# A byte mask loaded to seven partitions instead of 128, its largest spread by a product of ones

## The chip, the cores and the metric

The kernel runs on the 8 cores of one Trainium2 chip, each with its own two of the 16 sequences (batches) and no traffic between cores. The metric is the time on the device in microseconds of the slowest core. A core has TensorE (PE), VectorE (DVE), ScalarE (ACT), GpSimd (POOL) and SyncE (SP); SP and POOL issue the DMAs, which 16 DMA engines of the core carry out.

## The reference

One layer: cross-attention of 100 tokens to 361 keys with 16 query heads and 4 key and value heads, an ALiBi term and a mask over the keys, then a feed-forward layer whose weights are quantised to three values in groups of 64.

```python
Q = (layernorm(x) @ Wq) / sqrt(32);  K = ctx @ Wk;  V = ctx @ Wv
scores = Q K^T + slope * (key index - query index)
scores = where(mask[:, None, None, None, :], scores, finfo.min)   # mask: 16 x 361 bytes
x = x + softmax(scores) V @ Wo
w_hat = ternary_quant(w_gate_up), ternary_quant(w_proj)            # mean |w| of 64 as scale
gate, up = split(layernorm(x) @ w_hat_gu^T);  h = silu(gate) * up
x = x + rms_norm(h) @ w_hat_p^T
```

## The kernel before

Each core does everything for its two batches b = 0, 1. The order of each engine is written out by hand, and semaphores join them.

**Loads at the start.** SP issues, in this order: the two batches of `x`, `block64`, `ident`, the mask, `wk_s`, the transposed context of batch 0 (`ctx_s`, 722 KB), `wq_s` (1 MB), two small tables of seven rows (`kaux_s`, `kcol_s`), `wv_s`, and then, once the context of batch 0 has landed (line 211), that of batch 1. POOL issues the feed-forward weights in blocks of two units (`fetch`, line 273, `w_ffn`, 512 KB each): block 0 at once, blocks 1 to 3 after the layer norm's `rstd_of`, later ones behind waits for the attention's small transfers.

**The mask** is one row of 2 x 361 bytes per core. Line 203 loads it to all 128 partitions of `mask8` with a source that repeats (`to_broadcast`). VectorE turns it into floats (`mask_float`, line 532) and takes each batch's largest (`mask_some`, line 536, into `some`): 1 where a batch keeps any key, 0 where it keeps none. `some` goes into the key factors of the seven auxiliary partitions 96 to 102 (`key_factors`, line 542, with `kcol_s`; `key_rows`, line 551, with `kaux_s` and the mask itself), and, over all 128 partitions, as the scale by which the keys are taken out of PSUM (`k_high` on ScalarE, line 375; `k_low` on VectorE, line 563). So the mask is used on seven partitions, its largest on all.

**The front of the engines.** TensorE: the scale of weight unit 0 (`quant_to(1)`, line 730), the two `turn`s that transpose the normalised `x` (line 711), the scale of unit 1, `keys(0)` (line 718, waits for `wk_s` and the context), the query product in four parts (line 738, waits for `wq_s`; the scale of unit 2 stands in its middle), unit 3, `values(0)`, `keys(1)`. VectorE: layer norm, `mask_float`, `mask_some`, the quantisation of units 0 and 1, `key_factors`, `key_rows`, `k_low(0)`, unit 2, the low halves of the queries. ScalarE: `Abs` of units 0 and 1 (line 356), scales (line 365), `turned`, `k_high(0)`, `Abs` of units 2 and 3, the scale of unit 2, the queries.

**Then** SP writes keys and queries to DRAM and reads them back stacked (`write_k`, `write_q`, `read_k`, `read_q`, lines 217 to 238), so that `rows` (line 750) can form the scores whose maxima VectorE takes (line 595). `rows` of batch 1 wait for the last of these reads. Behind follow the exponentials, the attention, the output projection and the feed-forward layer, with the quantisation of the remaining weight units in between; the DMA engines add the quantised correction to the weights (line 280).

Of the kernel before, what the change touches and what calls it, by code (L numbers as in the profile page):

```python
# [6 lines left out]
F32 = mybir.dt.float32  # L7
# [10 lines left out]
P = 128  # L18
# [64 lines left out]
def xattn_ffn(nc, x, ctxT, mask, wq, wk, wv, wo, w_all, qaux, kaux, kcol, ident_h, block_h, out):  # L83
    with ExitStack() as ctx:
        def sb(name, shape, dt):
            return ctx.enter_context(nc.sbuf_tensor(name, shape, dt))
# [24 lines left out]
        ctx_s = sb("ctx_s", [P, B, KC, SK], F32)  # L111
        mask8 = sb("mask8", [P, B, SK], U8)
        some = sb("some", [P, B], F32)
        kaux_s = sb("kaux_s", [P, SK], F32)
        kcol_s = sb("kcol_s", [P, 3], F32)
        factor = sb("factor", [P, B, 2], F32)
# [48 lines left out]
        def many(names):  # L165
            return [sem(n) for n in names.split()]

        ident_ld, block_ld, mask_ld, kaux_ld, kcol_ld, set_done = many(
            "ident_ld block_ld mask_ld kaux_ld kcol_ld set_done")
        mask_f, some_done, factor_done, mterm_done, krow_done = many(  # L170
            "mask_f some_done factor_done mterm_done krow_done")
        stats_done, aggr_done, eps_added, rstd_done, z_done, zt_ps, z1_done, zh_done, zl_done = many(
            "stats_done aggr_done eps_added rstd_done z_done zt_ps z1_done zh_done zl_done")
        q_ps, qh_done, ql_done, k_ps, kh_done, kl_done, v_ps, v_done = many(
# [22 lines left out]
        @block.sync  # L197
        def _(sp):
            for b in range(B):
                sp.dma_start(xs[0:SQ, b, :], x[b]).then_inc(x_ld[b], 16)  # L200
            sp.dma_start(block64[:, :], block_h).then_inc(block_ld, 16)
            sp.dma_start(ident[:, :], ident_h).then_inc(ident_ld, 16)
            sp.dma_start(mask8[:, :, :].rearrange("p b s -> p (b s)"), mask.to_broadcast([P, B * SK])
                         ).then_inc(mask_ld, 16)
            sp.dma_start(wk_s[:, :, :], wk).then_inc(wk_ld, 16)
            sp.dma_start(ctx_s[:, 0, :, :], ctxT[0]).then_inc(ctx_ld[0], 16)
            sp.dma_start(wq_s[:, :, :], wq).then_inc(wq_ld, 16)
            sp.dma_start(kaux_s[ROW_AUX:ROWS, :], kaux).then_inc(kaux_ld, 16)
            sp.dma_start(kcol_s[ROW_AUX:ROWS, :], kcol).then_inc(kcol_ld, 16)
            sp.dma_start(wv_s[:, :, :], wv).then_inc(wv_ld, 16)  # L210
            sp.wait_ge(ctx_ld[0], 16)
            sp.dma_start(ctx_s[:, 1, :, :], ctxT[1]).then_inc(ctx_ld[1], 16)
            for b in range(B):
                sp.dma_start(qst[ROW_AUX:ROW_MAX, b, :, :].rearrange("p g c -> p (g c)"), qaux
                             ).then_inc(qaux_ld[b], 16)

            def write_k(b):

                sp.wait_ge(kl_done, b + 1)
                sp.dma_start(k_dram[b], kstage[:, b, :, :]).then_inc(k_wr[b], 16)  # L220

            def write_q(b):

                sp.wait_ge(ql_done, b + 1)
                sp.dma_start(q_dram[b], qstage[:, b, :, :]).then_inc(q_wr[b], 16)

            def stack(dst, src, b, halves, rd):
                for r, half in enumerate(halves):
                    sp.dma_start(dst[r * DH:(r + 1) * DH, b, :, :],  # L229
                                 src[b].rearrange("(g d) h c -> h d g c", g=G)[half]).then_inc(rd[b], 16)  # L230

            def read_k(b):
                sp.wait_ge(k_wr[b], 16)
                stack(kst, k_dram, b, (0, 0, 1), k_rd)

            def read_q(b):
                sp.wait_ge(q_wr[b], 16)
                stack(qst, q_dram, b, (0, 1, 0), q_rd)

            def key_rows(b):  # L240
                sp.wait_ge(krow_done, b + 1)
                sp.dma_start(kst[ROW_AUX:ROWS, b, :, :],  # L242
                             krow[ROW_AUX:ROWS, b:b + 1, :].to_broadcast([AUX, G, SK])).then_inc(krow_ld[b], 16)

            write_k(0)
            write_q(0)
            write_q(1)
            for b in range(B):
                key_rows(b)
            read_k(0)  # L250
            read_q(0)
            write_k(1)
            read_q(1)
            read_k(1)
            sp.dma_start(wo_s[:, :, :], wo).then_inc(wo_ld, 16)

            for b in range(B):

                for half, done in ((0, mh_done), (1, ml_done)):
                    sp.wait_ge(done, b + 1)  # L260
                    sp.dma_start(qst[ROW_MAX + half:ROW_MAX + half + 1, b, :, :], mrow[:, b, half, :]
                                 ).then_inc(m_rd[b], 16)

            for b in range(B):
                sp.wait_ge(y_done, b + 1)
                sp.dma_start(out[b], xs[0:SQ, b, :]).then_inc(y_st[b], 16)
            for b in range(B):
                sp.wait_ge(y_st[b], 16)
# [77 lines left out]
        def _(act):  # L346
# [27 lines left out]

            def k_high(b):
                act.wait_ge(k_ps, b + 1)
                act.wait_ge(some_done, 1)
                A(kstage[:, b, 0, :], ps[:, 6 - 2 * b, 0:SK], ACT.Copy, scale=some[:, b:b + 1]).then_inc(kh_done, 1)

            def values(b):  # L380
                act.wait_ge(v_ps, b + 1)
# [82 lines left out]
        def _(dve):  # L464
# [28 lines left out]
            def quant_to(end):  # L493

                for u in range(at[0], end):
                    scale, d = qs[:, u % RING, :], qd[:, u % RING, :]
                    if u < NU:
                        dve.wait_ge(scale_done, u + 1)
                        V.tensor_scalar(scale, scale, SCALE_MIN, None, ALU.max).then_inc(guard_done, 1)  # L499
                    signed(u - 1)  # L500
                    if u < NU:
                        dve.wait_ge(guard_done, u + 1)
                        if u >= RING:
                            added(u - RING)
                        V.tensor_tensor(d, qa[:, u % RING, :], scale, ALU.is_gt).then_inc(above_done, 1)  # L505
                    less(u - 1)
                    if u < NU:
                        dve.wait_ge(above_done, u + 1)
                        V.tensor_tensor(d, d, scale, ALU.mult).then_inc(kept_done, 1)  # L509
                    ready(u - 1)  # L510
                at[0] = max(at[0], end)
# [19 lines left out]

            def mask_float():
                dve.wait_ge(mask_ld, 16)
                V.tensor_copy(maskf[:, :, :], mask8[:, :, :]).then_inc(mask_f, 1)

            def mask_some():
                dve.wait_ge(mask_f, 1)
                V.tensor_reduce(some[:, :], maskf[:, :, :], AX.X, ALU.max).then_inc(some_done, 1)

            aux = slice(ROW_AUX, ROWS)  # L540

            def key_factors():
                dve.wait_ge(some_done, 1)
                dve.wait_ge(kcol_ld, 16)
                for b in range(B):
                    V.tensor_scalar(factor[aux, b, 0:1], some[aux, b:b + 1], kcol_s[aux, 0:1], kcol_s[aux, 1:2],
                                    ALU.mult, ALU.add).then_inc(factor_done, 1)
                    V.tensor_scalar(factor[aux, b, 1:2], some[aux, b:b + 1], kcol_s[aux, 2:3], None, ALU.mult
                                    ).then_inc(factor_done, 1)
# [12 lines left out]

            def k_low(b):
                dve.wait_ge(kh_done, b + 1)
                V.scalar_tensor_tensor(out=kstage[:, b, 1, :], in0=ps[:, 6 - 2 * b, 0:SK], scalar=some[:, b:b + 1],
                                       in1=kstage[:, b, 0, :], op0=ALU.mult, op1=ALU.subtract).then_inc(kl_done, 1)

            for step in (statistics, aggregate, z_of):
# [3 lines left out]
            mask_some()  # L572
            quant_to(1)
            quant_to(DVE_AT["k0"])
            key_factors()
            key_rows()
            k_low(0)
# [110 lines left out]
        def _(pe):  # L688
# [22 lines left out]
            def turn(k, bank):  # L711
                pe.wait_ge(z_done, k + 1)
                for kk in range(KC):
                    last = nc.tensor.transpose(ps[:, bank, kk * P:kk * P + SQ],
                                               zrow[0:SQ, k % B, kk * P:(kk + 1) * P], ident[0:SQ, 0:SQ])
                last.then_inc(zt_ps, 1)
# [6 lines left out]
            def values(b):  # L723
                for t, n in enumerate(KEYS):
                    last = product(ps[0:n, 7 - 2 * b, t * P:(t + 1) * P],
                                   [(ctx_s[:, b, k, t * P:t * P + n], wv_s[:, k, :]) for k in range(KC)])
                last.then_inc(v_ps, 1)
# [2 lines left out]
            quant_to(1)  # L730
            for b in range(B):
                turn(b, 4 + b)
            quant_to(PE_AT["k0"])
            pe.wait_ge(wk_ld, 16)
            keys(0)
# [6 lines left out]
                    quant_to(PE_AT["qq"])  # L742
            quant_to(PE_AT["q"])
            pe.wait_ge(wv_ld, 16)
            values(0)
            keys(1)
            quant_to(PE_AT["k1"])
# [244 lines left out]
```

## Time and profile before

| | us |
|---|---|
| median of 3 runs (lowest to highest) | 150.19 (149.71 to 150.69) |
| the profiled execution | 150.65 |
| its span, slowest core (core 1) | 148.8 |
| spans of all cores | 144.1 to 148.8 |
| busy on core 1: TensorE / VectorE / ScalarE / GpSimd | 113.2 / 108.6 / 78.6 / 38.7 |
| the chain that ended last, by engine | PE 41%, DMA 29%, DVE 11%, SP's queue 8%, ACT 4% |

The span runs from the first to the last instruction of a core; the time of the execution has some more around it. Busy times are sums over the whole span, and no engine is busy all through. In the rows below a number in square brackets after an instruction is the idle time of its engine just before it, and what ended it; L203 is line 203 of the kernel; SPq is the instruction by which SP issues a DMA. Times in a timeline are microseconds from the start of that core's span.

### The profile page before, as it was taken

How to read it: one execution, taken by the hardware profiler on the slowest of the kernel's cores; microseconds unless marked ns; L12 is line 12 of the kernel's file. 1: busy time of each engine (PE TensorE's matmuls, PEld its weight loads, DVE VectorE, ACT ScalarE, POOL GpSimd, SP SyncE). 2: the span in 40 equal slices, each digit the busy share in tenths (PEclk: the TensorE clock that was granted, in tenths of full speed). 3: DMA queues.
4: the chain of work that ended last, by engine and by line, in shares of the span. 5: the costliest groups of instructions: out<-in, count | busy, mean ns of one | idle time of the engine just before them, and what ended most of it. 6: DMA issues, size and time to landing. Idle time of an engine off the chain costs nothing.

```text
span 148.8 us, 2072 instructions; the slowest of 8 cores (144.1 to 148.8 us)
## 1 busy us (share of the span) xinstructions
PE 113.2 (76%) x738; PEld 69.2 (47%) x738; DVE 108.6 (73%) x205; ACT 78.6 (53%) x122; POOL 38.7 (26%) x55
## 2 busy tenths in 40 slices
PE   0001969999197788898779899649969999999980
PEld 0000528988043333222221434127949788778740
DVE  0512676893678677997299787959996999999640
ACT  3004815566445645775694345549898895542200
POOL 3360000000010106049443412412224444242020
PEclk9999999999757655559986999955999999999999
DMA  3948999954669766929999999610744675776003
GB/s 94 153 67 256 270 229 261 220 172 73 178 99 232 235 126 77 174 35 119 196 207 207 207 209 205 109 31 3 123 82 71 118 128 97 125 123 114 0 0 110
DMA packets 11592, 20.58 MB, mean 138 GB/s; under 512 B 1381, under 2 KB 4516, under 8 KB 11326
## 3 DMA queue, kind: packets, MB, share of 16 engines
q0 software_dynamic: 7296, 13.29, 53.7%
q1 hardware_dynamic: 4286, 7.16, 16.8%
q8 instruction: 6, 0.10, 0.3%
q14 instruction: 4, 0.03, 0.1%
HBM read 18.49 MB, written 1.19 MB: 132 GB/s over the span
## 4 chain that ended last, share of the span: by engine, by line
PE 41%; DMA 29%; DVE 11%; SPq 8%; ACT 4%; issue 3%; POOL 1%; ACTq 0%; DVEq 0%
PE ps L708 18%; DMA wq_s<-in_wq 12%; PE ps L912 9%; DMA qst<-mrow 5%; DMA w_ffn<-qd 5%; DMA kst<-k_dram 4%; PE ps L701 4%; PE ps L802 4%; DMA k_dram<-kstage 3%; SPq L229 2%; ACT qs L365 2%; SPq L242 2%; PE ps L769 2%; DVE qd L505 1%; DVE mx L595 1%
## 5 line engine op out<-in xcount | busy, mean ns | idle before, releaser
L356 ACT ACTIVATE qa<-w_ffn 128x1024 bf16<-128x1024 bf16 x24 | 25.1, 1053 | 17.2 <-DMA w_ffn<-in_w_all 17.2
L365 ACT ACTIVATE qs<-ps 128x1024 bf16<-128x1024 f32 x24 | 24.5, 1022 | 14.2 <-PE ps L701 13.9
L701 PE MATMUL ps<-qa,block 128*128 128x512 bf16 x48 | 17.9, 461 | 18.3 <-ACT qa L356 14.2
L280 POOL DMA_DIRECT2D w_ffn<-qd x22 | 21.0, 1052 | 26.6 <-DVE qd L481 26.4
L274 POOL DMA_DIRECT2D w_ffn<-in_w_all x12 | 11.5, 963 | 51.9 <-DMA qst<-q_dram 30.9
L708 PE MATMUL ps<-ctx_s,w_ffn 128*128 128x200 f16 x256 | 24.6, 257 | 0.0
L708 PEld LDWEIGHTS ps<-ctx_s,w_ffn 128*128 128x128 bf16 x256 | 23.3, 102 | 2.4 <-issue 0.5
L505 DVE TENSOR_TENSOR qd<-qa,qs 128x1024 bf16<-128x1024 bf16 x24 | 16.4, 683 | 4.2 <-DMA w_ffn<-qd 4.1
L595 DVE TENSOR_REDUCE mx<-ps 100x2 f32<-100x722 f32 x16 | 13.9, 903 | 5.2 <-PE ps L769 5.0
L509 DVE TENSOR_TENSOR qd<-qd,qs 128x1024 bf16<-128x1024 bf16 x24 | 16.4, 682 | 0.0
L481 DVE TENSOR_TENSOR qd<-qd,w_ffn 128x1024 bf16<-128x1024 bf16 x24 | 16.4, 681 | 0.0
L473 DVE SCALAR_TENSOR_TENSOR qd<-w_ffn,qd 128x512 uint32<-128x512 uint32 x24 | 16.3, 681 | 0.0
L701 PEld LDWEIGHTS ps<-qa,block 128*128 128x128 bf16 x48 | 4.3, 106 | 25.6 <-issue 22.1
L769 PE MATMUL ps<-kst,qst 101*100 101x361 f16 x32 | 11.2, 483 | 5.5 <-DMA qst<-q_dram 3.1
L912 PE MATMUL ps<-w_ffn,big 128*100 128x512 bf16 x64 | 14.8, 379 | 0.0
L390 ACT ACTIVATE big<-ps 128x400 f32<-128x400 f32 (+1 forms) x24 | 11.0, 501 | 6.8 <-PE ps L790 6.6
L499 DVE TENSOR_SCALAR qs<-qs 128x1024 bf16<-128x1024 bf16 x24 | 10.0, 418 | 3.4 <-ACT qs L365 3.4
L790 PE MATMUL ps<-qst,kst 103*128 103x400 f16 (+1 forms) x24 | 9.5, 446 | 2.3 <-ACT big L390 1.9
L769 PEld LDWEIGHTS ps<-kst,qst 101*100 101x100 f16 x32 | 5.4, 186 | 10.6 <-DMA qst<-q_dram 3.3
L912 PEld LDWEIGHTS ps<-w_ffn,big 128*100 128x100 bf16 x64 | 7.8, 125 | 5.1
L441 ACT ACTIVATE ctx_s<-ps 128x200 f32<-128x200 f32 x16 | 5.0, 336 | 6.1 <-PE ps L708 6.0
L334 POOL DMA_DIRECT2D ctx_s<-ctx_s x6 | 5.1, 843 | 10.8 <-ACT ctx_s L451 10.8
(67 smaller groups left out, 128.9 us busy)
## 6 DMA issues: line engine op xcount, KB each, us to landing
w_ffn<-in_w_all POOLq DMA_DIRECT2D x12, 512.0 KB, 11.6
w_ffn<-qd POOLq DMA_DIRECT2D x22, 256.0 KB, 7.0
ctx_s<-in_ctxT SPq DMA_DIRECT2D x2, 722.0 KB, 12.8
ctx_s<-ctx_s POOLq DMA_DIRECT2D x6, 200.0 KB, 3.1
wq_s<-in_wq SPq DMA_DIRECT2D x1, 1024.0 KB, 17.7
wo_s<-in_wo SPq DMA_DIRECT2D x1, 1024.0 KB, 7.9
qst<-q_dram SPq DMA_DIRECT2D x6, 100.0 KB, 4.1
kst<-k_dram SPq DMA_DIRECT2D x6, 90.2 KB, 4.5
```

The source lines that it names most:

```text
L280: pool.dma_start(w_ffn[:, u, :], qd[:, u % RING, :], accum_op=ALU.add).then_inc(w_acc[u % RING], 16)
L356: A(qa[:, u % RING, :], w_ffn[:, u, :], ACT.Abs, scale=2.0).then_inc(abs_done, 1)
L365: A(qs[:, u % RING, :], ps_scale, ACT.Copy).then_inc(scale_done, 1)
L473: V.scalar_tensor_tensor(out=d, in0=w_ffn[:, u, :].bitcast(U32), scalar=SIGNS, in1=d, op0=ALU.bitwise_and, op1=ALU.bitwise_or).then_inc(si ...
L481: V.tensor_tensor(d, d, w_ffn[:, u, :], ALU.subtract).then_inc(less_done, 1)
L505: V.tensor_tensor(d, qa[:, u % RING, :], scale, ALU.is_gt).then_inc(above_done, 1)
L509: V.tensor_tensor(d, d, scale, ALU.mult).then_inc(kept_done, 1)
L595: V.tensor_reduce(mx[0:SQ, b, 2 * n:2 * n + 2], ps[0:SQ, bank:bank + 2, 0:SK], AX.X, ALU.max, negate=True).then_inc(max_done, 1)
L701: last = nc.tensor.matmul(ps[:, e, :], block64[:, :], qa[:, u % RING, e * 512:(e + 1) * 512], start=True, stop=True)
L708: last = nc.tensor.matmul(dst, left, right, start=(i == 0), stop=(i == len(pairs) - 1))
L769: last = nc.tensor.matmul(ps[0:SQ, bank + head % 2, 0:SK], qst[0:ROW_MAX, b, g, a * SQ:(a + 1) * SQ], kst[0:ROW_MAX, b, g, :], start=True, ...
L912: last = nc.tensor.matmul(ps[0:SQ, 6 + b, :], h[:, 2 * j + mm, b * SQ:(b + 1) * SQ], w_ffn[:, proj_unit(j), mm * D:(mm + 1) * D], start=(j ...
```

## The change

The mask is loaded to the seven auxiliary partitions only. VectorE's float copy and maximum run on these seven. A new product on TensorE, after the `turn`s, multiplies a row of ones (one partition, 128 columns) with the row of the two largest values, so that all 128 partitions of PSUM bank 7 hold them; VectorE copies them to `some_all` behind the quantisation of units 0 and 1. `k_high` and `k_low` scale by `some_all`; `k_high` waits for that copy, and so does TensorE before `values(0)`, which writes the same bank. The order of the other instructions and the tables stay as they were.

```diff
-            sp.dma_start(mask8[:, :, :].rearrange("p b s -> p (b s)"), mask.to_broadcast([P, B * SK])
+            sp.dma_start(mask8[ROW_AUX:ROWS, :, :].rearrange("p b s -> p (b s)"), mask.to_broadcast([AUX, B * SK])
                          ).then_inc(mask_ld, 16)
...
             def k_high(b):
                 act.wait_ge(k_ps, b + 1)
-                act.wait_ge(some_done, 1)
-                A(kstage[:, b, 0, :], ps[:, 6 - 2 * b, 0:SK], ACT.Copy, scale=some[:, b:b + 1]).then_inc(kh_done, 1)
+                act.wait_ge(spread_done, 1)
+                A(kstage[:, b, 0, :], ps[:, 6 - 2 * b, 0:SK], ACT.Copy, scale=some_all[:, b:b + 1]).then_inc(kh_done, 1)
...
             def mask_float():
                 dve.wait_ge(mask_ld, 16)
-                V.tensor_copy(maskf[:, :, :], mask8[:, :, :]).then_inc(mask_f, 1)
+                V.tensor_copy(maskf[aux, :, :], mask8[aux, :, :]).then_inc(mask_f, 1)
 
             def mask_some():
                 dve.wait_ge(mask_f, 1)
-                V.tensor_reduce(some[:, :], maskf[:, :, :], AX.X, ALU.max).then_inc(some_done, 1)
+                V.tensor_reduce(some[aux, :], maskf[aux, :, :], AX.X, ALU.max).then_inc(some_done, 1)
+
+            def some_everywhere():
+                dve.wait_ge(some_ps, 1)
+                V.tensor_copy(some_all[:, :], ps[:, 7, 0:B]).then_inc(spread_done, 1)
...
-                V.scalar_tensor_tensor(out=kstage[:, b, 1, :], in0=ps[:, 6 - 2 * b, 0:SK], scalar=some[:, b:b + 1],
+                V.scalar_tensor_tensor(out=kstage[:, b, 1, :], in0=ps[:, 6 - 2 * b, 0:SK], scalar=some_all[:, b:b + 1],
...
             quant_to(DVE_AT["k0"])
+            some_everywhere()
             key_factors()
...
                 turn(b, 4 + b)
+            pe.wait_ge(some_done, 1)
+            pe.wait_ge(set_done, 2)
+            nc.tensor.matmul(ps[:, 7, 0:B], onesf[ROW_AUX:ROW_AUX + 1, :], some[ROW_AUX:ROW_AUX + 1, :],
+                             start=True, stop=True).then_inc(some_ps, 1)
             quant_to(PE_AT["k0"])
...
             pe.wait_ge(wv_ld, 16)
+            pe.wait_ge(spread_done, 1)
             values(0)
```

## Rows read from the trace of the kernel before

**Rows 1.** Cores view: span and mean granted TensorE clock of five cores.
```profile
core 0: 144.9 us, clock 0.918
core 1: 148.8 us, clock 0.885
core 2: 147.7 us, clock 0.908
core 3: 144.1 us, clock 0.916
...
core 7: 145.4 us, clock 0.894
```

**Rows 2.** Chain of waits in time order, core 1: start us, us, what.
```profile
4.91 17.69 DMA wq_s<-in_wq
...
22.64 2.97 PE ps L708 x16
...
49.43 0.63 PE ps L769 x2
```

**Rows 3.** Chain of waits, first rows of the second batch: cores 0, 7.
```profile
44.82 0.49 PE ps L769 x2
...
45.57 0.82 PE ps L769 x2
```

**Rows 4.** Timeline, first query products: cores 7, 0, 2, 5 in turn.
```profile
19.55 2.97 PE L708 MATMUL ps<-z1T,wq_s 128*128 128x200 f32 x16 [1.75 <-DMA wq_s<-in_wq]
...
20.41 2.97 PE L708 MATMUL ps<-z1T,wq_s 128*128 128x200 f32 x16 [0.19 <-DMA wq_s<-in_wq]
...
22.37 2.97 PE L708 MATMUL ps<-z1T,wq_s 128*128 128x200 f32 x16 [0.18 <-DMA wq_s<-in_wq]
...
22.93 2.97 PE L708 MATMUL ps<-z1T,wq_s 128*128 128x200 f32 x16 [1.94 <-DMA wq_s<-in_wq]
```

**Rows 5.** DMA view, 8 to 12 us of cores 1, 0; 12 to 14 likewise.
```profile
DMA packets 247, 0.35 MB, mean 87 GB/s; under 512 B 27, under 2 KB 133, under 8 KB 247
...
DMA packets 360, 1.15 MB, mean 288 GB/s; under 512 B 43, under 2 KB 90, under 8 KB 328
...
DMA packets 153, 0.54 MB, mean 268 GB/s; under 512 B 15, under 2 KB 26, under 8 KB 152
...
DMA packets 127, 0.59 MB, mean 295 GB/s; under 512 B 7, under 2 KB 10, under 8 KB 85
```

**Rows 6.** Windows view, core 1: busy by engine, clock, DMA share, GB/s.
```profile
9.00:11.00 2.00, 0.00 (x0) 0.00 (x0) 0.00 (x0) 0.00 (x0) 0.87 (x2) 1.00 0.41 53
```

**Rows 7.** DMA view, issues by line, core 1: KB each, us to landing.
```profile
mask<-in_mask SPq DMA_DIRECT2D x1, 90.2 KB, 11.4
```

**Rows 8.** Timeline of the front, core 1: start us, us, engine, line, operation.
```profile
13.96 0.54 DVE L534 CAST big<-mask 128x722 f32<-128x722 uint8 x1 [5.70 <-DMA mask<-in_mask]
...
14.53 0.91 DVE L538 TENSOR_REDUCE some<-big 128x2 f32<-128x722 f32 x1
...
15.05 1.54 PE L714 MATMUL ps<-ident,zrow 100*128 100x100 f32 x8
...
16.46 1.01 PE L701 MATMUL ps<-qa,block 128*128 128x512 bf16 x2
...
17.47 3.38 PE L708 MATMUL ps<-ctx_s,wk_s 128*128 128x361 f32 x8
...
23.44 0.28 DVE L546 TENSOR_SCALAR factor<-some,kcol_s 7x1 f32<-7x1 f32 x1 [2.04 <-DMA kcol_s<-in_kcol]
...
23.85 2.00 ACT L356 ACTIVATE qa<-w_ffn 128x1024 bf16<-128x1024 bf16 x2 [2.39 <-DMA w_ffn<-in_w_all]
```

**Rows 9.** Timeline, the mask taken by VectorE: cores 7 and 5.
```profile
10.95 0.54 DVE L534 CAST big<-mask 128x722 f32<-128x722 uint8 x1 [2.73 <-DMA mask<-in_mask]
...
14.12 0.54 DVE L534 CAST big<-mask 128x722 f32<-128x722 uint8 x1 [6.13 <-DMA mask<-in_mask]
```

**Rows 10.** Timeline, a small copy from PSUM, core 1.
```profile
50.91 0.24 DVE L600 COPY mc<-ps 16x100 f32<-16x100 f32 x1
```

**Rows 11.** Timeline, `Abs` of the second weight block, core 7.
```profile
21.11 2.00 ACT L356 ACTIVATE qa<-w_ffn 128x1024 bf16<-128x1024 bf16 x2 [2.70 <-DMA w_ffn<-in_w_all]
```

More of the change, by code:

```diff
@@ L113, in xattn_ffn @@
         some = sb("some", [P, B], F32)
+        some_all = sb("some_all", [P, B], F32)
         kaux_s = sb("kaux_s", [P, SK], F32)
@@ L169, in xattn_ffn @@
             "ident_ld block_ld mask_ld kaux_ld kcol_ld set_done")
-        mask_f, some_done, factor_done, mterm_done, krow_done = many(
-            "mask_f some_done factor_done mterm_done krow_done")
+        mask_f, some_done, some_ps, spread_done, factor_done, mterm_done, krow_done = many(
+            "mask_f some_done some_ps spread_done factor_done mterm_done krow_done")
         stats_done, aggr_done, eps_added, rstd_done, z_done, zt_ps, z1_done, zh_done, zl_done = many(
```

## The prediction

> **What bounds the kernel now.** I read the cores first, then the chain of waits of the slowest core, then the DMA figures of its front, and last the same front on other cores.
>
> The eight spans fall into two groups. Cores 0, 3, 4 and 7 need 144.1 to 145.4 us, cores 1, 2, 5 and 6 need 147.7 to 148.8 us; the ends of both groups and core 0 stand in [rows 1]. The time is that of the slowest core, here core 1.
>
> Its chain of waits begins with loads: `wq_s`, issued at 4.91 us, takes 17.69 us to land, the query product starts at 22.64 us on it, and the first matmul of the second batch's `rows` starts at 49.43 us [rows 2]. What lies behind that point is the same on every core: 148.8 - 49.43 = 99.4 us on core 1, 144.9 - 44.82 = 100.1 on core 0, 145.4 - 45.57 = 99.8 on core 7 [rows 1, 2, 3]. So a core's span is settled by its first 50 us, and these by the landing of the first loads: the query product starts at 19.55 us (core 7) to 20.41 (core 0) on the four short cores, and at 22.37 (core 2) to 22.93 (core 5) on the four long ones, core 1 among them at 22.64 [rows 2, 4]. A difference of about 2.7 us there comes out as one of about 3 us at the end. Later work does not hide it.
>
> Where do the long cores lose it? Between 8 and 12 us core 1 moves 0.35 MB at 87 GB/s, core 0 in the same 4 us 1.15 MB at 288 GB/s; from 12 to 14 us they are nearly alike, 268 and 295 GB/s [rows 5]. Core 1's engines are not busy in the hole either: from 9 to 11 us their share is 0.41 at 53 GB/s [rows 6]. And the hole is made of small rows: of core 1's 247 packets between 8 and 12 us, 133 - 27 = 106 have 512 to 2047 bytes [rows 5]. Of the loads issued by then only two have rows of that size, the identity (512 bytes) and the mask (722 bytes, line 203). The mask is a load in which 128 partitions each read the same 722 bytes; it lands 11.4 us after its issue though it is 90.2 KB [rows 7]. VectorE takes it at 13.96 us on core 1 and 14.12 on core 5, but at 10.95 on core 7 [rows 8, 9]. That is 3.0 to 3.2 us, the size of the difference at the query product.
>
> SP's loads stand in one queue: `wk_s`, `ctx_s`, `wq_s`, `kaux_s`, `kcol_s` were issued behind the mask. That a load waits for those ahead of it is seen at `kcol_s`, 84 bytes: VectorE still waits for it until 23.44 us, after `wq_s` has landed [rows 8].
>
> **The change part by part.** All sums are against the profiled execution: span 148.8 us, time 150.65, so 1.85 us lie around the span. Its time is 0.46 us above the median of the runs shown, 150.19; I take 0.46 off at the end.
>
> *The load, 128 rows to 7.* 121 of 128 rows, 87 KB, leave the queue ahead of `wk_s`, `ctx_s` and `wq_s`. No row shows a mask of seven rows, so I bound it. By bytes alone, 87 KB cost 0.3 us at core 0's 288 GB/s and 1.0 us at core 1's 87 GB/s [rows 5]. By the hole, a long core becomes like a short one: core 1's query product moves from 22.64 us to the middle of 19.55 and 20.41, 19.98, which is 2.7 us; and the short cores carry the mask too, so a little more is possible: 1.0 us if the wait of core 7's VectorE for its mask, 2.73 us, went by a good third [rows 2, 4, 9]. So the gain lies between 0.3 and 3.7 us. I take 2.7 for the hole, nearest to the rows of the same load on the short cores, and 0.3 for the bytes that these also lose: 3.0 us.
>
> The Trainium skill, DMA: Bandwidth & Descriptors, section "Anatomy of one DMA", fits a DMA (there one issued from GpSimd; the mask's is SP's) as about 2.0 us plus its bytes at 436 GB/s. An estimate by that page, 87 KB over 436 GB/s, takes only 0.2 us off, and the sum would be 150.0 us. The trace does not bear it out for this load, which needed 11.4 us [rows 7], but the page's rule is the third rival below, priced there from rows.
>
> *Mask to float and the maximum* on 7 partitions instead of 128: the same 722 elements a partition, so the same 0.54 and 0.91 us [rows 8], only started earlier. VectorE waits 5.70 us for the mask now [rows 8]; it gets to the first quantised unit no later.
>
> *The product of ones* (new, on TensorE after the second `turn`). The nearest row is that of a `turn`: 1.54 us for eight transposes of 100 columns, 0.19 each [rows 8]; the product has two columns, so 0 to 0.2 us, and up to 0.5 with the hand-over. It waits for the maximum. If the mask lands as on core 7, the maximum is there at 10.95 + 1.45 = 12.4 us, while the `turn`s on core 1 end at 15.05 + 1.54 = 16.59 us [rows 8, 9]; even with the mask of now it is there at 15.4. Behind it on TensorE stand unit 1 of the quantisation, `keys(0)` and the query product. On core 1, `keys(0)` ends at 20.85 us and the engine then idles for `wq_s` until 22.64 [rows 2, 8], so 0.2 us are covered; on core 0 the idle time left ahead of the query product is 0.19 us [rows 4], so there all of 0.2 just fits and of 0.5 some 0.3 show. I take 0.2 us on the path.
>
> *The copy of the spread maximum* (new, on VectorE, behind units 0 and 1). Nearest row: a copy out of PSUM of 16x100, 0.24 us [rows 10]. On VectorE it precedes `key_factors`, which waits 2.04 us for `kcol_s` [rows 8], so it is covered. ScalarE's `k_high(0)` now waits for it, and behind that the next two `Abs`, which wait 2.39 us for weights on core 1 and 2.70 on core 7 [rows 8, 11]. Nothing on the path; with that cover gone it would be 0.24 us plus what `k_high` starts later.
>
> *The wait ahead of `values(0)`* comes long after the copy: nothing. The read of `some_all` instead of `some` by `k_high` and `k_low` costs the same.
>
> Late next is the second weight block, whose `Abs` starts at 23.85 us on core 1 and 21.11 on core 7 [rows 8, 11]: it shares the engines with SP's queue, so it comes earlier with it, but not by more than to core 7's place, which my 19.98 + 0.3 allows for.
>
> Sum for core 1: 148.8 - 3.0 + 0.2 = 146.0 us. The short cores stay at or under core 7's 145.4, so the slowest is still about 146.0. With 1.85 around it, 147.85; less 0.46, 147.4 us.
>
> **The rivals.**
> - *Two cores only trade places.* If what core 0 moves so fast between 8 and 12 us is what core 1 leaves it, both get the mean, 0.75 MB; core 1 gains 0.40 MB, at 268 GB/s 1.5 us: 148.8 - 1.5 = 147.3, time 148.7. Core 0 would be late by the same 1.5, 146.4, still shorter. For it: the two are complementary in time. Against it: together they move 375 GB/s from 8 to 12 us but 563 from 12 to 14 [rows 5], so there is room. The Trainium skill, HBM Reference, "Specifications (TRN2)", says that two cores share one memory domain of about 716 GB/s, by which either could have about 358. The rows show less than that in both stretches, so by that page the sharing is no bound here.
> - *The gain is greater:* the short cores' own mask phase goes too, 3.7 instead of 3.0 us, and the slowest is a core like 7: 144.8 span, 146.2 us.
> - *It doesn't do what it says:* the long cores' hole is no matter of the mask but of other traffic at that time; then only the bytes count, 0.3 to 1.0 us, say 0.5: 149.7 us. For it: core 0 has the same mask and no such hole. Against: the hole is filled with the mask's row size, and ends where the mask lands.
> - *Slower:* the small load comes as late as the other seven-row load, `kcol_s`, at 23.44 us. Then the maximum is there at 24.9, the product at 25.4, unit 1 (1.01) and `keys(0)` (3.38) follow [rows 8], and the query product starts at 29.8, 7.2 us later than now: about 157 us. It decides only once the mask lands after 22.64 - 3.38 - 1.01 - 0.5 - 1.45 = 16.3 us. Against it: the load keeps its place ahead of `wk_s`, and lands by 13.96 even with 128 rows.
>
> **How the numbers follow.** Forecast 0.62; trade 0.14; greater gain 0.07; bytes only 0.12; slower 0.05. About 1% is what a measurement of this kernel can tell from no change; 1% under the median is 148.7 us. Faster by more: the forecast, the greater gain and half of the trade, 0.76. Within 1%: the rest of the trade and bytes only, 0.19. Slower 0.05. The forecast's own range is 146.2 to 148.6. For 8 in 10 the range reaches down below the greater gain, to 145.4, and up to bytes only, 149.7.
>
> **What would show it.** On cores 1, 2, 5 and 6: the hole between 8 and 12 us filled, the mask taken by VectorE before 11 us, `wq_s` landed near 20, `rows` of the second batch near 46.5, and the remaining 99 to 100 us unchanged. The short cores move by under 1 us. TensorE's new product waits for nothing, and `k_high(0)` is later than VectorE's copy by no more than a hand-over. I am wrong if the hole stays with the mask's rows gone, if core 0 or 7 becomes slower than now by as much as core 1 gains, or if `Abs` of the second weight block stays near 23.85 us while `wq_s` comes earlier.

## The result, and the profile after

The changed kernel takes 153.72 us (four executions, 153.25 to 154.93) beside 150.06 us for the kernel before: ratio 1.025, 95% interval 1.018 to 1.032. It is slower, though not clearly by more than 2%. The ratios leave out some executions in which a core is long because its clock fell, so beside them stand medians of all executions and counts of those whose slowest span is 150.5 us or more, and only executions with a core at a mean clock under 0.86 are left out of the counts.

The cores of the profiled execution (153.25 us), to be laid beside [rows 1]:

```profile
core 0: 146.9 us, clock 0.897
core 1: 144.0 us, clock 0.906
core 2: 142.4 us, clock 0.905
core 3: 148.6 us, clock 0.886
core 4: 145.1 us, clock 0.886
core 5: 151.5 us, clock 0.869
core 6: 142.5 us, clock 0.896
core 7: 148.2 us, clock 0.889
```

The mean of the eight spans is 146.1 us; it was 146.5. What got worse is the slowest core, and the time goes by that one. In each pair of neighbours (0 and 1, 2 and 3, ...) one core is again long and one short, as before, though which one differs between executions.

**The front went as forecast.** Timelines after: the mask on core 5, the query product on cores 2 and 7 (the earliest and the latest; the row of core 7 ends where its view was cut off), then copy and `k_high(0)` on core 1.

```profile
10.75 0.53 DVE L535 CAST big<-mask 7x722 f32<-7x722 uint8 x1 [2.62 <-DMA mask<-in_mask]
11.32 0.90 DVE L539 TENSOR_REDUCE some<-big 7x2 f32<-7x722 f32 x1
...
17.83 2.87 PE L714 MATMUL ps<-z1T,wq_s 128*128 128x200 f32 x16
...
20.14 2.19 PE L714 MATMUL ps<-z1T,wq_s 128*128 128x200 f32 x12
...
19.96 0.15 DVE L543 COPY some_all<-ps 128x2 f32<-128x2 f32 x1
20.21 0.57 ACT L379 ACTIVATE kstage<-ps,some_all 128x361 f16<-128x361 f32 x1 [3.04 <-DVE some_all L543]
```

Core 5 takes its mask at 10.75 us, where it had taken it at 14.12 [rows 9]. No core starts its query product later than 20.14 us; the long ones had started at 22.37 to 22.93 [rows 4].

**Further back the gain is gone.** The chain of waits of core 5, first before (span 148.4 us), then after; only the transfers and a few steps between are shown.

```profile
4.16 18.73 DMA wq_s<-in_wq
...
37.38 4.96 DMA k_dram<-kstage
...
43.17 6.11 DMA kst<-k_dram
49.37 0.83 PE ps L769 x2
...
52.21 3.22 DMA qst<-mrow
```
```profile
4.25 15.55 DMA wq_s<-in_wq
...
33.51 4.31 DMA k_dram<-kstage
...
38.79 7.08 DMA kst<-k_dram
...
45.97 0.57 PE ps L780 x2
...
48.54 4.75 DMA qst<-mrow
...
58.77 5.33 DMA qst<-mrow
...
65.16 8.42 DMA w_ffn<-qd
```

The lead is 3.09 us when `wq_s` has landed, 3.87 where the keys are written out, 3.40 at the first rows of the second batch, and 3.67 when the read of `mrow` is issued. Then that read takes 4.75 us for 3.22, the one of the other batch 5.33, and the adds to `w_ffn`, on which the chain goes on, 8.42. The chain of core 5 before does not go over the last two; that of core 1 before does, and shows them at 4.37 and 6.99 us:

```profile
60.73 4.37 DMA qst<-mrow
...
66.42 6.99 DMA w_ffn<-qd
```

VectorE meets the adds at weight unit 8, whose quantisation takes the buffer that the add of unit 2 has to leave first. `attended(0)` is VectorE's last step of the attention of batch 0, and `project(0)` the output projection behind it on TensorE. What then follows on core 5 after, in the timelines of VectorE and TensorE:

```profile
73.67 0.69 DVE L506 TENSOR_TENSOR qd<-qa,qs 128x1024 bf16<-128x1024 bf16 x1 [5.17 <-DMA w_ffn<-qd]
...
84.60 6.63 PE L714 MATMUL ps<-wo_s,oT 128*100 128x512 f32 x8 [1.94 <-DVE oT L621]
```

VectorE restarts at unit 8 at 73.67 us; before it did so at 73.9 us on this core. Of 3 us of lead 0.2 are left there, and 0.9 where `project(0)` starts (84.60 us for 85.52). Then a loss begins: TensorE has finished its own work, idles 1.94 us for `attended(0)`, and `project(0)` takes 6.63 us where every core before took 3.6. The windows view of core 5 after and of core 1 before, 85 to 90 us (busy time by engine, then TensorE's clock, DMA share, GB/s):

```profile
85.00:90.00 5.00, 5.00 (x7) 1.65 (x6) 2.30 (x4) 0.00 (x0) 0.84 (x1) 0.50 1.12 208
...
85.00:90.00 5.00, 4.98 (x45) 2.44 (x46) 3.10 (x7) 2.22 (x3) 0.84 (x1) 1.00 1.12 208
```

The clock is 0.50, the lower of its two levels (1.2 of 2.4 GHz). Cores 3 and 7 have the same in part: `project(0)` 5.34 and 5.03 us. Core 5 loses 0.9 us more at the first products of the feed-forward layer, where 32 of them take 5.07 us for 4.32 before and the two ahead of them 1.01 for 0.89. Counted from the first rows of the second batch to the end, core 5 takes 151.5 - 45.97 = 105.5 us, core 3 102.9, core 7 101.2, core 0 101.1 and the short cores 98.1 to 100.0; before, it was 99.0 to 100.2 on all eight.

### The profile page after: what moved, and what is told of

It reads as the page before. It is cut to its first block, busy times and chain, and to the rows that moved or that the text cites. A ratio compares the mean times of both kernels' runs of the same rounds, so it can differ in the third digit from the quotient of the medians.

```text
span 151.5 us, 2079 instructions; the slowest of 8 cores (142.4 to 151.5 us)
## 1 busy us (share of the span) xinstructions
PE 117.3 (77%) x740; PEld 71.4 (47%) x740; DVE 108.3 (72%) x206; ACT 78.5 (52%) x122; POOL 38.2 (25%) x55
## 4 chain that ended last, share of the span: by engine, by line
PE 43%; DMA 30%; DVE 14%; issue 3%; SPq 3%; ACT 3%; POOL 1%; ACTq 0%; DVEq 0%
PE ps L714 26%; DMA wq_s<-in_wq 10%; PE ps L923 9%; DMA qst<-mrow 7%; DMA w_ffn<-qd 6%; DMA kst<-k_dram 5%; PE ps L707 3%; DMA k_dram<-kstage 3%; DVE qd L506 2%; DVE qd L510 2%; DVE qd L474 2%; DVE qd L482 2%; PE ps L780 2%; ACT qs L366 1%; DVE mx L601 1%
## 5 line engine op out<-in xcount | busy, mean ns | idle before, releaser
L707 PE MATMUL ps<-qa,block 128*128 128x512 bf16 x48 | 17.4, 450 | 15.8 <-ACT qa L357 11.8
L714 PE MATMUL ps<-ctx_s,w_ffn 128*128 128x200 f16 x256 | 25.4, 262 | 0.0
L714 PEld LDWEIGHTS ps<-ctx_s,w_ffn 128*128 128x128 bf16 x256 | 23.9, 103 | 2.6 <-issue 0.6
L707 PEld LDWEIGHTS ps<-qa,block 128*128 128x128 bf16 x48 | 4.2, 105 | 21.8 <-issue 19.5
L780 PE MATMUL ps<-kst,qst 101*100 101x361 f16 x32 | 10.4, 432 | 4.8 <-DMA kst<-k_dram 3.6
L801 PE MATMUL ps<-qst,kst 103*128 103x400 f16 (+1 forms) x24 | 10.0, 467 | 3.7 <-DMA qst<-mrow 1.8
L714 PE MATMUL ps<-wo_s,oT 128*100 128x512 f32 x16 | 10.3, 804 | 2.1 <-DVE oT L621 2.1
L780 PEld LDWEIGHTS ps<-kst,qst 101*100 101x100 f16 x32 | 4.3, 157 | 10.2 <-DVE mx L601 4.9
## 6 DMA issues: line engine op xcount, KB each, us to landing
w_ffn<-in_w_all POOLq DMA_DIRECT2D x12, 512.0 KB, 10.9
```

Of the source, the lines that this page charges most:

```text
L707: last = nc.tensor.matmul(ps[:, e, :], block64[:, :], qa[:, u % RING, e * 512:(e + 1) * 512], start=True, stop=True)
L714: last = nc.tensor.matmul(dst, left, right, start=(i == 0), stop=(i == len(pairs) - 1))
L780: last = nc.tensor.matmul(ps[0:SQ, bank + head % 2, 0:SK], qst[0:ROW_MAX, b, g, a * SQ:(a + 1) * SQ], kst[0:ROW_MAX, b, g, :], start=True, ...
```

## The experiments

Three theories, then a fourth. T1: a long core has its lead eaten at the adds, and then loses at `project(0)`, by the clock. T2: product, copy and their waits cost it. T3: the two cores of a pair hold each other up when they start together. T4: the loss belongs to a clock dip of that first measurement.

**The load alone** (undoes the product: product, copy and the waits on them are gone, and `k_high`, shown here, and `k_low` take a tile of ones).

```diff
-                act.wait_ge(spread_done, 1)
+                act.wait_ge(set_done, 2)
-   A(kstage[:, b, 0, :], ..., scale=some_all[:, b:b + 1])
+   A(kstage[:, b, 0, :], ..., scale=onesf[:, b:b + 1])
```

> The changed kernel without its product and without the copy of it: the bytes come to seven partitions, and k_high and k_low take their factor from the tile of ones, which holds the largest of these bytes only where every batch has a kept key (the spreading of the largest is left out of the computation). Three theories of why the changed kernel took 153.7 us and the one before 150.1. T1, the front gained as forecast, but the long cores give it back behind unit 8, where VectorE waits for the adds to w_ffn, and lose more in project(0), which TensorE reaches early, idles before and then runs at the lower of its two clocks (5.0 to 6.6 us for 3.6): the same here, since the front is the same, 152 to 154. T2, the product, its copy and the waits on them delay the chain: without them the hole of 3 us is the whole change, 146 to 148. T3, without the hole the two cores of a pair run in step and slow each other's transfers between 30 and 65 us: as T1, 152 to 155.

Ratio 1.000 (0.994 to 1.006), median of all ten 152.31 us; the slowest span is 150.5 us or more in 4 of 9 executions. The median lies where T1 and T3 had it, the ratio below. Not 146 to 148: without the product the front's gain doesn't reach the end either, so T2 is not why it is missing.

**The product alone** (the load back at 128 partitions).

```diff
-   sp.dma_start(mask8[ROW_AUX:ROWS, ...], mask.to_broadcast([AUX, B * SK])
+   sp.dma_start(mask8[:, ...], mask.to_broadcast([P, B * SK])
```

> The changed kernel with the bytes loaded to all 128 partitions as before, so the hole of the mask on half the cores is back; product, copy and waits stay. T2: the product and its waits cost, so slower than before by 2 per cent or more, 153 to 156. T1 and T3: the loss comes with the missing hole, so within 1 per cent of before, 149.5 to 151.5, and project(0) at 3.6 us on every core by T1, the second core of each pair again some 3 us behind by T3.

Ratio 1.003 (0.997 to 1.009), median of all eleven 152.34 us, 150.5 or more in 5 of 10. This lies between the theories: not the 2% of T2, but more long executions than the kernel before has. The hole is back on one core of each pair (query products at 22.2 to 22.4 us on four cores, at 19.1 to 20.5 on the others). `project(0)` of core 2, a short one, shows T1's loss without any gain at the front, in the timeline of this run:

```profile
81.01 6.42 PE L714 MATMUL ps<-wo_s,oT 128*100 128x512 f32 x8 [2.30 <-DVE oT L621]
```

**Distinct rows for the mask** (the kernel before, its 128 rows apart in memory).

```diff
-   mask.to_broadcast([P, B * SK])
+   mask                              # 128 rows in HBM, all alike
```

> The kernel before, whose mask load to 128 partitions reads 128 rows that stand apart in memory in place of one row read 128 times; nothing else differs. If the hole of the cores 1, 2, 5 and 6 comes from reading one row again and again, it vanishes here at the same bytes (q product at 18 to 20 us on all cores), and then T1 and T3 give the time of the changed kernel, 152 to 155, with none of its product; T2 gives 146 to 148. If the hole comes from the bytes, it stays and the time is that of before, 149.5 to 151.5.

The hole goes at the same bytes: the mask is taken at 10.9 to 12.0 us and the query product starts at 19.8 to 21.8 on all eight cores. The time is 151.36 us, ratio 1.008 (1.003 to 1.013): the front is evened out, with none of the change's product, and nothing is gained. That is less than the 152 to 155 us of T1 and T3, and `project(0)` keeps 3.6 us on all cores here. So it is not the product that eats the gain.

**`attended(0)` early on VectorE.**

```diff
-DVE_AT = {..., "sums0": 10, "o0": 12, ...}
+DVE_AT = {..., "sums0": 10, "o0": 10, ...}
```

> The changed kernel with VectorE's attended(0) ahead of units 10 and 11 in its order in place of behind them (DVE_AT o0 10 for 12). T1: TensorE no longer idles before project(0), which takes 3.6 us on all cores; attended(1) keeps its place, so the long cores gain the 1.5 to 3 us that project(0) had lost, 149 to 152. T2: no change, 153 to 154.5. T3: the transfers between 30 and 65 us stay long and VectorE still waits for the adds at unit 8, so at most 1 us, 152.5 to 154.5.

`project(0)` takes 3.6 us on all eight cores, as T1 expects. But the idle time moves to `project(1)`: it is 1.80 us there on all eight cores, and on five of them the clock falls (5.36 to 5.37 us), on three it does not (3.68). The timeline of TensorE on core 3 of this run, whose span is 149.6 us:

```profile
83.57 3.60 PE L714 MATMUL ps<-wo_s,oT 128*100 128x512 f32 x8
...
90.71 5.37 PE L714 MATMUL ps<-wo_s,oT 128*100 128x512 f32 x8 [1.80 <-DVE oT L621]
```

Of its four executions two took 160.46 and 161.73 us, with two cores at a mean clock of 0.78 to 0.79; the others, 151.47 and 152.66 us (ratio 1.011, 0.999 to 1.022), are too few to price it.

**The changed kernel again.**

> The changed kernel once more, beside the kernel before and beside the next two. In its first profile TensorE's granted clock lay at 0.81 to 0.92 between 25 and 35 us on all eight cores, which neither the kernel before nor the runs with the load alone, the product alone or attended(0) early showed (1.00 there). T1 (the loss is project(0) at the lower clock on a long core): the slowest core again has project(0) over 4.5 us in most executions, 152 to 154.5. T4, the loss is the dip between 25 and 35 us and belongs to that first measurement: without the dip it measures as the run with the load alone did, 149.5 to 151.5. T3 (the cores of a pair hold each other up from 30 to 65 us whoever starts first): one core of each pair some 3 us behind the other again, with the front of all eight within 1 us, and no core gains more than 1 us at attended(1) against the long cores of before.

154.05 us in the median of five (151.70 to 156.03) beside 150.27; the ratio, 1.013 (0.993 to 1.033), rests on the two fastest. There is no dip between 25 and 35 us this time, the clock is 1.00 on all cores there, and the loss is back: T4 falls. The slowest core of its profile has `project(0)` as T1 says; the timeline of its core 7, span 152.8 us:

```profile
85.90 6.67 PE L714 MATMUL ps<-wo_s,oT 128*100 128x512 f32 x8 [1.94 <-DVE oT L621]
```

In both measurements together the slowest span is 150.5 us or more in 7 of 8 executions, and the slowest core is one with a mean clock of 0.869 to 0.887 in 8 of 8. Of the kernel before, 4 of 78 reach 150.5. The load alone stood at 4 of 9, so a part of the product in this loss is not excluded.

**Filler ahead of `project(0)`.**

```diff
             pe.wait_ge(wo_ld, 16)
+            for i in range(6):
+                nc.tensor.matmul(ps[:, 5, :], block64[:, :], qa[:, 0, 0:512], start=True, stop=True)
             project(0)
```

> The changed kernel with six matrix products of 128x512 whose result is never used put on TensorE straight ahead of project(0) (about 1.5 us, in a bank that project(1) writes afresh), so that TensorE is busy while it waits for attended(0). T1: project(0) takes 3.6 us on all cores and the cores at a mean clock of 0.89 and less go, 1 to 3 us below the rerun of the changed kernel, 149 to 151. T3 and T4: the same as the rerun, to 0.5 us.

151.23 us in the median of all ten (150.31 lowest), ratio 1.004 (1.000 to 1.008), and none of 8 executions at 150.5 or more. The timeline of TensorE on core 7 of this run:

```profile
84.78 1.46 PE L877 MATMUL ps<-qa,block 128*128 128x512 bf16 x6
86.08 3.60 PE L715 MATMUL ps<-wo_s,oT 128*100 128x512 f32 x8
```

The six products (1.46 us) stand where it idled, the clock of 85 to 90 us is 1.00, and `project(0)` takes 3.60 to 3.68 us on all cores. On cores 1 and 4 TensorE still idles 1.2 us behind them, and `project(0)` keeps 3.68. Against the rerun this is 2.8 us. T1's second half is shown: what makes the changed kernel slower than the one before is the clock at `project(0)`. That the front's 3 us are missing is not explained by it.

**The adds first.**

```diff
             for b in range(B):
                 pool.wait_ge(m_rd[b], 32)
-                fetch(2 * EARLY + B + b)
                 for u in range(B * b, B * b + B):
                     add(u)
+                fetch(2 * EARLY + B + b)
```

> The changed kernel with the two adds to w_ffn that POOL issues behind the read of a batch's maxima put ahead of the fetch of two units that stands there now. VectorE waits 4.9 to 5.5 us for the first of them on the long cores of the changed kernel at unit 8. T1 and T3, which both have this wait on the path of the long cores: it ends 1 to 2 us earlier and attended(1) and the end come as much earlier, 1 to 2 us below the rerun. If the units fetched behind it are then late, or if the wait is hidden, no change, to 0.5 us.

151.28 us in the median of four (149.54 to 153.95), 2.8 us below the rerun. But two of the four are at 150.5 or more, and the profile is of one that took 150.00, where `project(0)` takes 3.6 us on all cores. The wait at unit 8 is gone on all cores, and `attended(0)` comes no earlier on the long ones. The timeline of VectorE on core 0 of this run:

```profile
75.47 0.26 DVE L615 RECIPROCAL rsum<-ps 100x16 f32<-100x16 f32 x1 [2.66 <-PE ps L822]
...
79.12 0.69 DVE L506 TENSOR_TENSOR qd<-qa,qs 128x1024 bf16<-128x1024 bf16 x1 [2.02 <-DMA w_ffn<-qd]
```

It now waits 2.66 us for TensorE's `turn_sums(0)`, which hangs on the same reads of `mrow`, and 2.02 us for a later add; `attended(0)` starts at 83.0 to 83.8 us on the long cores, where it had started at 82.6 to 83.9. So the adds were only the last of several things that come late together, and T1's first half is not the whole of it.

**Four cores** (`core_ids` 0, 2, 4, 6).

> The changed kernel on the cores 0, 2, 4 and 6 alone; the outputs of the other four are not computed. T3: no core has a partner, so all four run as the short cores of a pair did or better (attended(1) at 84 to 86 us, spans 142 to 144, the second read of qst 4.3 us or less). If the long core of a pair is long for a reason of its own, two of the four or more are long here too, attended(1) at 88 to 90 and spans of 146 to 148.

Spans of 146.0, 142.6, 148.2 and 145.0 us: two long, two short. Whether they were placed one to a pair the profile does not say, so this decides nothing; the runs on one and two cores below were made for that.

**What the filler gives the kernel before, and the load alone.** The same six products in both.

> The kernel before with the same six products ahead of project(0) as in the run of the changed kernel with filler (1.004 of before, 1.0004 to 1.008). T1: the kernel before loses little at project(0) (3.6 us on all cores of its profile), so the filler gives it nothing and costs up to 0.5 us where attended(0) is early: 150 to 151, and the changed kernel with filler is no slower than this one. If the filler helps both alike, so that the changed kernel stays as far behind as it was, T1 is not the difference: 147 to 149.

> The changed kernel without product, copy and their waits (the spreading of the largest is left out, as in the run with the load alone), with the filler ahead of project(0). What is left of T2 once the clock is held: if product, copy and waits cost nothing on the path, the same as the changed kernel with filler, 150.3 to 151.3; if they cost the 0.5 us by which the product pushes TensorE's work behind it, 149.8 to 150.8; if the front's whole 3 us had been eaten by them, 147 to 148.5.

The kernel before with filler: 151.34 us, ratio 1.008 (1.004 to 1.012). The load alone with filler: 151.00, ratio 1.007 (1.002 to 1.011). With the clock held, the change is thus worth 1.004 - 1.008 = -0.4%, or 0.6 us, with intervals that overlap (each ratio is to runs of the kernel before made beside it); and product, copy and waits cost nothing that can be told from zero (1.004 with, 1.007 without).

**Adds first and filler; then also a filler ahead of the second batch's rows.**

```diff
                 if n == 0:
+                    if b:
+                        pe.wait_ge(max_done, max(k for k in range(i) if ROW_BANKS[k] == ROW_BANKS[i]) + 1)
+                        for _ in range(12):
+                            nc.tensor.matmul(ps[:, 4, 0:P], ctx_s[:, 0, 0, 0:P], wv_s[:, 0, 0:P], start=True, stop=True)
                     pe.wait_ge(q_rd[b], 48)
```

> The changed kernel with both edits, adds ahead of the fetch and the filler ahead of project(0). The adds alone took VectorE's wait at unit 8 away, but TensorE's own chain (attend, turn_sums) and the fetch then let attended(0) start at 83.0 to 83.8 us on the long cores, where it had started at 82.6 to 83.9; its unhindered executions took 149.5 and 150.0. By T1 the filler takes the executions with one core at a lower clock away: 149.3 to 150.5, level with the kernel before. If adds and filler add up, below 149.

> The same with twelve narrow products more, whose result is never used, ahead of the rows of the second batch, where TensorE waits 3 to 4.4 us for its keys and after which its granted clock stands at 0.50 from 45 to 65 us in every kernel so far. If that wait is why the clock falls, the clock stays at 1.00 behind it, the rows and columns take 0.5 us for 0.8 and attended(1) comes 1 to 3 us earlier on all cores: 146.5 to 149. If the clock falls anyway, no change from the run with adds and filler, or up to 1 us more where the products end later than the keys.

150.86 us (1.006, 1.002 to 1.009) and 150.83 us (1.005, 1.001 to 1.009): neither beats the kernel before. The windows of core 1, 45 to 55 us, adds and filler, then with the rows' filler too:

```profile
45.00:50.00 5.00, 2.09 (x7) 1.15 (x8) 1.74 (x4) 2.91 (x3) 0.71 (x1) 0.53 0.77 228
50.00:55.00 5.00, 4.16 (x12) 1.58 (x12) 3.68 (x6) 2.10 (x3) 0.44 (x1) 0.50 0.60 101
```
```profile
45.00:50.00 5.00, 3.37 (x22) 1.97 (x20) 2.72 (x6) 3.83 (x4) 0.71 (x1) 1.00 0.69 224
50.00:55.00 5.00, 3.04 (x11) 1.27 (x10) 2.28 (x4) 1.45 (x2) 1.04 (x2) 0.57 0.47 82
```

The clock holds to 50 us (1.00 for 0.53) and falls all the same just behind it, before TensorE waits for `mrow`: two products that take 0.59 us at 47.47 take 1.06 at 50.99. The read of `mrow` is issued 1.5 us earlier, at 49.20 for 50.75, but takes 4.47 us for 3.51, and nothing is gained at the end.

**One core, two cores, and the kernel before on one core.**

```diff
-    r = _run(nc, cores, core_ids=list(range(CORES)))
+    r = _run(nc, cores[:1], core_ids=[0])         # then [0, 1], then [0, 2]
```

> The changed kernel on core 0 alone; the outputs of the other seven cores are not computed, here and in the next three. In every run on eight cores one core of each pair (0 and 1, 2 and 3, 4 and 5, 6 and 7) is some 3 us longer than the other, and with the front even the long one takes 52.5 to 55.8 us from its q product to VectorE's restart at unit 8, the short one 48.4 to 51.1; with the front staggered (the kernel before, the product alone) the long one takes 50.3 to 51.9. T3: alone every execution is a short one, spans of 139 to 145 us, q product to restart 51 or less. If a core is long for reasons of its own, about half of the executions lie at 147 to 149.

> The changed kernel on the cores 0 and 1. T3: one of the two is long in every execution (146.5 to 150 us) and the other short (142 to 145.5), as on eight cores. If what makes a core long is the load of all eight cores, both are short: 140 to 145.

> The changed kernel on the cores 0 and 2. T3: if these are of two pairs, both run as the single core does, 139 to 145 us, and neither is long. If any two cores hold each other up, or if the two are placed side by side whatever their numbers, one of them is long as in the run on 0 and 1.

> The kernel before on core 0 alone. If the hole of the mask comes from the partner's load of the same kind, it is gone here: the mask is taken at 11 us or earlier, the q product starts at 20.5 us or earlier, and the span is that of the changed kernel on one core to 1 us. If the load of one row to 128 partitions makes the hole by itself, it is there in about half of the executions (q product at 22.4 to 22.9).

| run | spans of all executions, us |
|---|---|
| changed, core 0 alone | 142.2, 140.3, 142.0, 139.9 |
| changed, cores 0 and 1 | 145.3/148.3, 149.7/143.7, 143.7/145.9, 143.9/146.0 |
| changed, cores 0 and 2 | longer core 146.8 to 150.2, shorter core 143.6 to 147.8, in ten |
| before, core 0 alone | 142.1, 139.0 |

Alone, the core is short in all four executions. With one other core working, one of the two is 2.1 to 6.0 us longer every time. The load of the other six is not needed for it. In the profile of cores 0 and 1 the long one takes 8.24 us for the adds and the short one 7.29, and they restart at unit 8 at 74.4 and 69.9 us; the core alone does so at 67.59. These are a row of the chain of waits of core 1, one of core 0's, and one of VectorE's timeline in the run on one core:

```profile
66.09 8.24 DMA w_ffn<-qd
```
```profile
62.48 7.29 DMA w_ffn<-qd
```
```profile
67.59 0.69 DVE L506 TENSOR_TENSOR qd<-qa,qs 128x1024 bf16<-128x1024 bf16 x1 [3.58 <-DMA w_ffn<-qd]
```

The run on 0 and 2 behaves like 0 and 1; whether the two were placed side by side, or any two cores do this, stays open. The kernel before, alone, has no hole: it takes its mask, 128 partitions wide, at 10.72 us, moves 362 GB/s between 8 and 12 us, and starts its query product at 17.73, as two rows of its timeline show:

```profile
10.72 0.54 DVE L534 CAST big<-mask 128x722 f32<-128x722 uint8 x1 [2.88 <-DMA mask<-in_mask]
```
```profile
17.73 2.87 PE L708 MATMUL ps<-z1T,wq_s 128*128 128x200 f32 x16
```

Its time alone, 142.4 us (two executions), and that of the changed kernel alone, 143.0 (four), don't differ by more than either varies.

So T3 is shown in its main point: a core is long because another one works beside it, and the hole at the mask was one form of that. From its query product to VectorE's restart at unit 8 the long core needs 49.8 to 51.9 us (median of twelve cores 50.9) where the other core of its pair started 1.7 to 3.5 us ahead of it: the kernel before, without and with filler, and the product alone. Where the two start less than 2 us apart, whichever is ahead, it needs 51.4 to 55.7 us (median of 28 cores 53.1): the changed kernel twice and with filler, the load alone without and with it, distinct rows, `attended(0)` early. The short one needs 48.4 to 51.1 us either way. That the start together is what lengthens it is read from these groups, which touch at their edges; no run shifted the start alone. Which resource the two share stays open too: between 55 and 60 us in the first profile of the changed kernel core 5 moves 79 GB/s at a DMA share of 0.70, and core 4 166 GB/s at 1.01.

## Why the prediction was wrong

*The load: right as to the front.* The hole vanished on all long cores, the mask is taken at 8.6 to 10.8 us, the query product moves by 3.1 us on core 5, and from the latest core to the latest by 2.8 (forecast 2.7 to 3.0), and the first rows of the second batch start at 45.0 to 47.0 us on six of the eight cores, at 44.4 and 43.0 on the other two (forecast near 46.5). The mask rows as the seat of the hole were right; their cause was half read: the hole wants one row read by 128 partitions and a second core at work. Distinct rows take it away, and so does a core alone.

*"Later work does not hide it", and "the remaining 99 to 100 us unchanged": the steps that failed.* They came from three cores that agreed on the stretch behind the second batch's first rows. But in that profile the other core of the pair was always 2.2 to 3.3 us ahead or behind. On the long cores the stretch now takes 101.1 to 105.5 us. Two terms were missing. One is about 2 us (medians of 53.1 for 50.9 from query product to unit 8) for slower transfers while the other core does the same: the two reads of `mrow` and the adds take 16.7 to 18.5 us together on the four long cores' chains, 14.6 to 16.0 before on the three whose chain goes over them. The other is 1.4 to 3.1 us at `project(0)` whenever the clock falls there.

*The clock was no term at all.* Over the eight profiles on eight cores without filler, `project(0)` takes 5.03 to 6.67 us on seven cores, and on each TensorE had idled 1.00 to 2.30 us just ahead of it; seven others idled 1.14 to 2.13 us and kept 3.65. The kernel before has one core of eight with such an idle time, the changed kernel three of eight in both of its profiles. Why there is more of it: the front brings TensorE's own chain forward, while VectorE's unit 8, for the adds, stays where it was. What decides between the seven and the seven stays open; ahead of `project(1)`, with `attended(0)` early, the same 1.80 us brought the clock down on five cores and not on three. The Trainium skill, TensorE: Matmul & The Clock Gate, section "What's actually happening", says that an idle array drops to half clock; the 0.50 at `project(0)` on core 5 agrees, and the filler's 3.60 us as well.

*The product, +0.2 us:* it takes 0.58 us on core 1, over the 0.5 that bounded it, and pushes what is behind it; with the clock held its price can't be told from zero. *The copy, "nothing on the path":* half right. It takes 0.15 us, but `k_high(0)` is released by it on six of the eight cores (core 1 above); no run shows that this matters at the end. Why the product alone makes long executions more frequent (5 of 10) is open.

*The rivals.* "Trade places" came nearest: there the two cores give and take at the front; in fact they did so later. It was priced by bytes (1.5 us gained), and weighed down by the sum of both cores' rates. Its sign was core 0 or 7 slower by as much as core 1 gains: they are 2.0 and 2.8 us slower in the first profile, core 1 4.8 faster, but which core of a pair is long differs between executions. The Trainium skill, HBM Reference, "Specifications (TRN2)", advises to benchmark a DMA-bound change with the pair active. The trace bears it out: alone, 142.4 and 143.0 us show neither the hole nor the loss. The share of 358 GB/s that the same page gives each core is not what binds here, where none of the rows of 40 to 65 us in cores 4 and 5 is over 216 GB/s. The "slower" rival had another mechanism (a late mask) and did not happen. Two slips in the sums change nothing here: the span of the greater gain is 148.8 - 3.7 + 0.2 = 145.3 us by the forecast's own terms, not 144.8, and the times of trade and bytes only leave out the product's 0.2.

## What to carry to other kernels

A hole on one core of two can be the place where contention between them is paid; taking it away may only move the payment to the next transfers that both issue at once. Before pricing such a gain, run the kernel on one core and on two. Where an engine is brought forward and the one it meets is not, look at what its idle time does to the clock of the next product; with eight cores, one of them with a fallen clock sets the time.

## What was not expected

One row read by 128 partitions makes a hole only when another core is at work: 3 us here, none in the profile of a core alone and none with 128 distinct rows of the same bytes. Whether the other core has to make the same load for it was not tried. And in the first profile of the changed kernel TensorE's clock lay between its two levels on all eight cores; in the windows view of core 5:

```profile
25.00:30.00 5.00, 5.00 (x35) 4.49 (x34) 5.00 (x10) 3.31 (x6) 0.00 (x0) 0.91 0.78 191
30.00:35.00 5.00, 5.00 (x27) 3.81 (x26) 1.73 (x4) 2.42 (x3) 0.00 (x0) 0.81 0.70 171
```

The rerun shows 1.00 there, with TensorE as busy from 25 to 30 us (4.95 to 5.00 of 5), and the same loss behind it; what set it off is open.
